# Ten filler matmuls in the second chunk's first step, and the first chunk's keys projected one step earlier and partly copied by ScalarE's queue

## The chip, the cores and the metric

The kernel runs as one program on the 8 cores of one Trainium2 chip. The batch has four sequences; two cores share each. The time is that of the slowest core in microseconds (us) of device time, as the median of several runs. An execution under the hardware profiler gives the traces read here.

## The reference

Three residual layers follow each other on x (4 x 512 x 128), each behind a layer norm: a Mamba block (a state-space scan), an attention block (causal self-attention, then cross-attention to 154 context tokens) and a mixture of 8 experts of which each token takes one. All in float32.

```python
def step(h, inp):                       # 512 times, over the tokens
    dt_t, B_t, C_t, x_t = inp
    dA = jnp.exp(dt_t[..., None] * A)
    dBx = dt_t[..., None] * B_t[:, None, :] * x_t[..., None]
    h = dA * h + dBx                    # 256 channels x 16 states
    return (h, jnp.sum(h * C_t[:, None, :], axis=-1))
y = (ys.transpose(1, 0, 2) + xc * Dp) * silu(z)
x = x + mamba(layernorm(x))             # y @ W_out
h = mha(layernorm(x), causal=True)      # 16 heads of 8
x = x + mha(h, ctx, ctx, causal=False)
x = x + moe(layernorm(x))               # top 1 of 8
```

## The kernel before, in words

Each core computes 256 of the 512 tokens of a sequence. For those it runs the scan over all 512 tokens before and including its own, in two chunks of 256 tokens (the first chunk is masked out on a core that has the first half of the tokens), and then attention and experts for its own chunk only. Keys and values of the self-attention are needed from both chunks.

All five engines have their own program, written out by hand in the order in which the instructions run; semaphores join them. In the code `pe` is TensorE, `act` ScalarE, `dve` VectorE, `pool` GpSimd, and `sp` SyncE, which issues every DMA of this kernel. An instruction that waits holds up everything behind it on its engine.

**The scan.** The 16 states are taken in 8 pairs; a step is named (chunk, pair), (0, 0) to (1, 7), and `order` lists them. In a step TensorE spreads the pair's C over 128 partitions (`spread_c`, L1274) and turns the pair's scaled input into PSUM (`drive`, L1256, transposes, three steps ahead). VectorE scans (`scan`, L933), then multiplies the states with the spread C (`weigh`, L953). TensorE sums the weighed states over the pairs in one PSUM bank (`sum_states`, L1289); of the first pairs GpSimd adds a half (L536), which TensorE adds in at the end (`add_pool_sum`, L1296). `spread_c` of a step waits until the step before is weighed. A chunk ends with the gating (`gate_y`, VectorE L962), the output projection (`project_out`, L1308), the residual, and the next norm.

**Fillers.** `keep_busy(n, bank)` (L1166) issues n matmuls of a 128x512 operand of zeros in bf16 into a PSUM bank that nobody reads at that time. They wait for nothing, and the kernel has them in many places.

**The first chunk's keys.** As soon as chunk 0 is normalised and turned, ScalarE copies it out of PSUM (`axnt_copy`, L723), and TensorE projects its keys (`project_kv(0)`, L1334) in step (1, 5), behind that step's sums. ScalarE adds the bias twice: once as the bf16 first part (`first_part`, L719) and once in float32 (L770). GpSimd splits off two more bf16 parts (`first_key_parts`, L560 to L564). Each of the three parts is copied by three DMAs into `k_stack`, the stack of keys of all heads (`stack`, L386), nine copies in all, on SyncE's queue; the first part's wait for `part0` and for GpSimd's zeroing of the stack (`low_rows`), the others for GpSimd's split (`k0_split`). The second chunk's keys and the queries do not go by DMA: TensorE picks the heads' rows (L1411, L1420, L1424) and ScalarE and VectorE write them into the stacks (L789, L791, L1051). The first `max_self` (L1437) waits for the nine copies, for the pads, for the context's values and for those writes; 32 row maxima follow, then the scores.

The kernel's step (1, 0) has no sums: that step's `continue` leaves them to step (1, 1).

Of the kernel before, what the change touches and what calls it, by code (L numbers as in the profile page):

```python
# [18 lines left out]
CH = NQ  # L19
# [14 lines left out]
PARTS = 3  # L34
# [57 lines left out]
def decoder_kernel(nc, x, ctx_tokens, w_in_d, cw_row, w_xp_d, w_bc_d, w_dt_d, cols_d, rows_d, mats_d, w1_d, w2_d, b2_d, out):  # L92
    ctx = ExitStack()
    with ctx:
# [302 lines left out]
        @block.sync  # L397
        def _(sp):
            xt = x.rearrange("(t p) d -> p t d", p=P)
            sp.dma_start(x_tok[:, 0:CT, :], xt[:, 0:CT, :]).then_inc(x_in[0], 16)  # L400
            sp.dma_start(w_in[:, 0:DI], w_in_d[:, 0:DI]).then_inc(w_x_in, 16)
            sp.dma_start(taps_in[:, :], cw_row.rearrange("(a p) -> a p", p=P)).then_inc(taps_from, 16)
            sp.dma_start(cols[:, :], cols_d).then_inc(cols_in, 16)
            sp.dma_start(x_tok[:, CT:T, :], xt[:, CT:T, :]).then_inc(x_in[1], 16)
            sp.dma_start(w_in[:, DI:2 * DI], w_in_d[:, DI:2 * DI]).then_inc(w_z_in, 16)
            sp.dma_start(w_xp[:, :, :], w_xp_d.rearrange("(d p) e -> p d e", p=P)).then_inc(w_xp_in, 16)
            sp.dma_start(w_bc[:, :, :], w_bc_d.rearrange("(d p) e -> p d e", p=P)).then_inc(w_xp_in, 16)
            sp.dma_start(w_dt[:, :], w_dt_d).then_inc(w_xp_in, 16)
            sp.dma_start(mats[:, :], mats_d).then_inc(mats_in, 16)
            sp.dma_start(rows[:, :], rows_d.partition_broadcast(P)).then_inc(rows_in, 16)  # L410
            sp.dma_start(ctok[:, 0, :], ctx_tokens[0:P, :]).then_inc(ctx_in, 16)
            sp.dma_start(ctok[0:SK - P, 1, :], ctx_tokens[P:SK, :]).then_inc(ctx_in, 16)

            sp.wait_ge(consts.sem, consts.at("pad_row"))
            sp.dma_start(k_stack[PAD_ROW:PAD_ROW + 1, :, 0:CH], pad_row).then_inc(pad_in, 16)
            sp.dma_start(w1[:, :, :], w1_d).then_inc(ffn_in, 16)
            sp.dma_start(w2[:, :, :, :], w2_d).then_inc(ffn_in, 16)
            sp.dma_start(b2r[:, :], b2_d).then_inc(ffn_in, 16)

            for j in range(PARTS):  # L420
                stack(sp, "k0", j, k_stack[:, :, 0:CH])
            for j in range(PARTS):
                stack(sp, "k2", j, k2_stack[:, :, 0:SK])
            for g in range(G):
                sp.wait_ge(nm_sb.sem, nm_sb.at(g))
                sp.dma_start(q_stack[NM_ROW:KEXP, GH * g:GH * (g + 1), :], nmT[:, g, :]).then_inc(nm_in[g], 16)
            for a in range(2):
                sp.wait_ge(nm2_sb.sem, nm2_sb.at(a))
                sp.dma_start(q2_stack[NM_ROW:KEXP, a * H // 2:(a + 1) * H // 2, :], nmT2[:, a, :]).then_inc(nm2_in[a], 16)
            for t in range(CT):  # L430
                sp.wait_ge(ye_acc.sem, ye_acc.at((E - 1, t)))
                sp.dma_start(out[tile(t), :], acc[:, t, :]).then_inc(stored, 16)
            sp.wait_ge(stored, CT * 16)
# [183 lines left out]
        def _(act):  # L617
# [13 lines left out]
            def a_rstd_of(c):  # L631
                ts = slice(CT * c, CT * (c + 1))
                rstd(a_rstd, lambda s: (c, s), a_stat, a_stat.at((c, "ag1")), ars[:, ts], amv[:, ts, 1])
# [120 lines left out]
            for s in order:  # L754
                if nxt(*s, DA_RING):
                    decays(*nxt(*s, DA_RING))
                if s == (0, 3):
                    ut_copy1()
                if nxt(*s, SCALE_AHEAD):
                    scale_turned(*nxt(*s, SCALE_AHEAD))  # L760
                if s == (0, 2):
                    first_decays()
                if s == (1, 3):
                    a_rstd_of(0)
                if s == (1, 4):
                    axnt_copy(0)
                if s == (1, 5):
                    first_part("k0", ps[:, 7, 256:512], "bk1")
                    act.wait_ge(dt1_sb.sem, dt1_sb.at("dt"))
                    k0_sb.by(nc.scalar.activation(rest["k0"][:, :], ps[:, 7, 256:512], ACT.Identity, bias=col("bk1")), "k0")  # L770
            a_rstd_of(1)
            ctx_copy()
            axnt_copy(1)
# [383 lines left out]
        def _(pe):  # L1157
# [5 lines left out]
            def keep_busy(n, bank):  # L1163

                for _ in range(n):
                    mm(ps[:, bank, :], busy[:, 0:P], busy[:, :], start=True, stop=True)  # L1166
# [99 lines left out]
            def spread_c(c, p):  # L1266
                bc_ready(c)
                if c_bank(c, p) != c_bank(0, 0):
                    pe.wait_ge(scanned.sem, scanned.at((c, PAIRS - 2)))
                elif back(c, p):  # L1270
                    pe.wait_ge(weighed.sem, weighed.at(back(c, p)))
                for n in range(2):
                    at = N + 2 * p + n
                    last = mm(ps[:, c_bank(c, p), chunk(n)], select[:, at:at + 1].to_broadcast([PARTS * 2 * N, P]), bcs[:, c, :], start=True, stop=True)  # L1274
                c_ps.by(last, (c, p))
# [53 lines left out]
            def project_kv(c):  # L1329
                pe.wait_ge(axnt.sem, axnt.at(c))  # L1330
                if c:
                    pe.wait_ge(k0_sb.sem, k0_sb.at("k0"))
                    proj_ps.by(mm(ps[:, 0, 0:NQ], mat("wq1"), axnT[:, chunk(c)], start=True, stop=True), "q")
                proj_ps.by(mm(ps[:, 7, 256:512], mat("wk1"), axnT[:, chunk(c)], start=True, stop=True), f"k{c}")  # L1334
                if c:
                    project_v(c)
# [21 lines left out]
            for s in order:  # L1358
                if nxt(*s, 2):
                    spread_c(*nxt(*s))  # L1360
                if s == (1, 5):
                    spread_c(*order[-1])
                if nxt(*s, 3):
                    drive(*nxt(*s, 3))
                if s == (0, 2):
                    turn_u(1)
                if s == (1, 0):
                    continue
                if s == (1, 1):
                    sum_states(1, 0)  # L1370
                if s == (1, 4):
                    keep_busy(3, 7)
                if s == (1, 5):
                    keep_busy(2, 1)
                if s[1] == (5 if s[0] else 6):
                    add_pool_sum(s[0])
                sum_states(*s)
                if s[1] == 3:
                    add_dp(s[0])
                if s == (1, 1):  # L1380
                    project_out(0)
                if s == (1, 4):
                    turn_xn(0)
                if s == (1, 5):
                    project_kv(0)
            keep_busy(3, 1)
            project_out(1)
            project_v(0)
# [334 lines left out]
```

## Time and profile before

| | us |
|---|---|
| median of 3 runs | 207.69 (207.68 to 208.83) |
| profiled execution | 209.15 |
| its span, slowest core (core 0) | 207.0 |
| spans of all cores | 202.9 to 207.0 |
| TensorE busy, core 0 | 181.6 (88%) |
| VectorE, ScalarE, GpSimd busy | 124.6, 117.1, 54.0 |

The span is the time from a core's first to its last instruction; 2.15 us of the profiled execution lie around it. Times of the trace count from the start of each core's span. A row names engine, line, operation and tiles (output <- inputs), the number of instructions merged in it, and in brackets how long the engine had idled before it and what ended that. "issue" there means that nothing on an engine that the profile sees ended it. PE is TensorE, DVE VectorE, ACT ScalarE, POOL GpSimd, SPq the queue of SyncE. A float32 matmul shows as two passes, so that one instruction of the program can be two in the trace.

### The profile page before, as it was taken

What the parts mean: (1) busy time and instruction counts of PE and PEld (TensorE: products, weight loads), DVE (VectorE), ACT (ScalarE), POOL (GpSimd) and SP (SyncE); (2) the same over time, 40 slices, a digit from 0 to 9 for tenths busy, and PEclk for the clock granted to TensorE, in tenths of its full rate; (3) what the DMA queues carried; (4) which work ended last, traced back from release to release, by engine and by line L of the source; (5) the groups of instructions that cost most, each with busy time, mean ns of one, the idle gap of its engine ahead of it and who ended that gap; (6) DMA issues with size and microseconds to landing.
All of it is one profiled execution on the core that took longest, in us unless ns stands there. A gap on an engine that the chain in (4) does not pass through costs nothing.

```text
span 207.0 us, 3418 instructions; the slowest of 8 cores (202.9 to 207.0 us)
## 1 busy us (share of the span) xinstructions
PE 181.6 (88%) x1223; PEld 113.7 (55%) x1232; DVE 124.6 (60%) x236; ACT 117.1 (57%) x252; POOL 54.0 (26%) x94
## 2 busy tenths in 40 slices
PE   7899886796949869997998999988899879999994
PEld 2545664464626644555664555433444456799994
DVE  3696499999999599445779881112791234121212
ACT  3478899999667040135784757713616632545360
POOL 6394557994726363305000000000000000000000
PEclk9999999999995999999999999999999999999999
DMA  3940996000000000266200000000000000000000
GB/s 77 199 141 2 294 291 234 0 0 0 3 0 0 0 0 3 35 55 53 46 0 2 3 1 1 3 0 0 3 2 2 3 0 0 3 0 0 0 5 25
DMA packets 5289, 7.71 MB, mean 37 GB/s; under 512 B 2239, under 2 KB 4889, under 8 KB 4889
## 3 DMA queue, kind: packets, MB, share of 16 engines
q1 hardware_dynamic: 5273, 7.49, 15.4%
q8 instruction: 10, 0.16, 0.3%
q14 instruction: 6, 0.05, 0.1%
HBM read 6.36 MB, written 0.13 MB: 31 GB/s over the span
## 4 chain that ended last, share of the span: by engine, by line
PE 52%; DVE 16%; issue 6%; ACT 3%; POOL 1%; DVEq 0%; POOLq 0%; ACTq 0%
PE ps L1636 7%; PE ps L1629 7%; PE ps L1289 5%; PE ps L1166 4%; DVE negm L1059 3%; DVE wy L953 3%; PE ps L1479 3%; PE ps L1411 3%; PE ps L1437 2%; PE ps L1487 2%; PE ps L1467 2%; PE ps L1256 2%; DVE hs L933 2%; PE ps L1424 1%; DVE negm L1104 1%
## 5 line engine op out<-in xcount | busy, mean ns | idle before, releaser
L933 DVE TENSOR_TENSOR_SCAN hs<-dA,ps 128x1024 f32<-128x1024 f32 x16 | 36.4, 2277 | 2.9 <-PE ps L1256 2.9
L701 ACT ACTIVATE dA<-dts,a_neg 128x255 f32<-128x255 f32 x64 | 27.1, 496 | 4.8 <-DVE hs L933 4.3
L1166 PE MATMUL ps<-busy 128*128 128x512 bf16 x98 | 27.9, 408 | 1.8 <-DVE dA L880 1.2
L1289 PE MATMUL ps<-wy,ident 128*128 128x512 f32 x42 | 22.1, 637 | 0.0
L1059 DVE TENSOR_REDUCE negm<-ps 128x1 f32<-128x384 f32 (+1 forms) x32 | 18.6, 619 | 5.2 <-PE ps L1438 4.9
L862 ACT ACTIVATE wy<-ps,cols 128x256 f32<-128x256 f32 x32 | 13.0, 468 | 13.1 <-PE ps L1636 11.4
L953 DVE TENSOR_TENSOR wy<-hs,ps 128x1024 f32<-128x1024 f32 x16 | 19.2, 1206 | 0.0
L820 ACT ACTIVATE hs<-ps 128x896 f32<-128x896 f32 x16 | 14.6, 915 | 7.0 <-PE ps L1467 6.9
L1256 PE MATMUL ps<-ident,hs 128*128 128x128 f32 x128 | 17.7, 282 | 0.5 <-POOL hs L511 0.5
L511 POOL TENSOR_TENSOR hs<-uT,bt 128x512 f32<-128x512 f32 x16 | 16.5, 1039 | 5.4 <-DVE uT L1024 4.7
L1166 PEld LDWEIGHTS ps<-busy 128*128 128x128 bf16 x107 | 10.4, 102 | 11.9 <-issue 3.9
L1636 PEld LDWEIGHTS ps<-w,wy 128*128 128x128 f32 x128 | 16.3, 192 | 0.8 <-issue 0.2
L1636 PE MATMUL ps<-w,wy 128*128 128x128 f32 x128 | 16.5, 276 | 0.0
L1152 DVE SCALAR_TENSOR_TENSOR late<-ps,wte,late 128x128 f32<-128x128 f32 x16 | 4.9, 347 | 19.2 <-PE ps L1636 19.2
L1629 PE MATMUL ps<-late,w 128*128 128x256 f32 x64 | 16.1, 382 | 0.0
L1256 PEld LDWEIGHTS ps<-ident,hs 128*128 128x128 f32 x128 | 15.4, 146 | 1.3 <-POOL hs L511 0.7
L1274 PE MATMUL ps<-bcs,select 96*128 96x256 bf16 x32 | 6.1, 278 | 11.0 <-DVE wy L953 10.9
L689 ACT ACTIVATE hs<-uT,bt 128x256 f32<-128x256 f32 x32 | 14.2, 496 | 0.6 <-DVE uT L1024 0.6
L1077 DVE COPY spa<-ps 128x256 f32<-128x256 f32 x8 | 3.4, 424 | 15.8 <-PE ps L1586 9.3
L1274 PEld LDWEIGHTS ps<-bcs,select 96*128 96x128 bf16 x32 | 2.3, 97 | 18.9 <-issue 18.8
L1437 PE MATMUL ps<-k_stack,q_stack 89*128 89x384 bf16 (+1 forms) x32 | 10.3, 356 | 1.8 <-issue 1.4
L1629 PEld LDWEIGHTS ps<-late,w 128*128 128x128 f32 x64 | 11.2, 191 | 1.1
(238 smaller groups left out, 303.0 us busy)
## 6 DMA issues: line engine op xcount, KB each, us to landing
w<-in_w SPq DMA_DIRECT2D x2, 2048.0 KB
mats<-in_mats SPq DMA_DIRECT2D x1, 1028.0 KB, 8.3
k_stack<-parts_k SPq DMA_DIRECT2D x9, 64.0 KB
k_stack<-parts_k SPq DMA_DIRECT2D x9, 38.5 KB
x_tok<-in_x SPq DMA_DIRECT2D x2, 128.0 KB, 3.1
w_in<-in_w_in SPq DMA_DIRECT2D x2, 128.0 KB, 3.3
rows<-in_rows SPq DMA_DIRECT2D x1, 196.0 KB, 8.3
out_x<-late SPq DMA_DIRECT2D x2, 64.0 KB, 1.6
```

The costliest lines, as they stand in the source:

```text
L511: scaled_sb[0].by(pool.tensor_tensor(scaled(p)[:, 0, :, :], uT[:, c, 0, :].unsqueeze(1).to_broadcast([P, 2, DI]), bt[:, c, p, 0, :].unsque ...
L701: last = nc.scalar.activation(dA[:, order.index((c, p)) % DA_RING, d, n, 1:CH], dts[:, c, d, 1:CH], ACT.Exp, scale=a_neg[:, d, 2 * p + n:2 ...
L820: probs.by(nc.scalar.activation(pth[:, h % PT_RING, :], psf[:, at:at + CAUSAL], ACT.Exp, scale=SCALE), h)
L933: scanned.by(nc.vector.tensor_tensor_scan(states, dA[:, k % DA_RING, :, :, :].rearrange("p d n t -> p (d n t)"), driven, 0.0, ALU.mult, AL ...
L953: weighed.by(nc.vector.tensor_tensor(wy[:, k % W_RING, :, :, :].rearrange("p d n t -> p d (n t)"), hs[:, p, :, :, :].rearrange("p d n t -> ...
L1059: s_max.by(nc.vector.tensor_reduce(negm[:, h // GH, i, h % GH:h % GH + 1], ps[:, n % MAX_RING, 0:CH + P * (i + 1)].unsqueeze(1), AX.X, ALU ...
L1166: mm(ps[:, bank, :], busy[:, 0:P], busy[:, :], start=True, stop=True)
L1256: last = mm(ps[:, drive_bank(p) + d, at:at + P], scaled(p)[:, t, n, tile(d)], ident[:, :], start=(t == 1 and n == 0), stop=(t == 0 or c == ...
L1289: last = mm(two(ps[:, 5, :]), ident[:, :], wy[:, order.index((c, p)) % W_RING, :, n, :], start=(p == 0 and n == 0), stop=(p == PAIRS - 1 a ...
L1437: mm(ps[:, n % MAX_RING, 0:w], q_stack[0:KMAX, h, tile(i)], k_stack[0:KMAX, h, 0:w], start=True, stop=False)
L1629: up_ps.by(mm(ps[:, n // 2 % 4, chunk(n % 2)], w1[:, e, tile(f)], fxnT[:, :], start=True, stop=True), (e, f))
L1636: last = mm(ps[:, 4 + e % 2, tile(t)], h1[:, (e * FC + f) % H1_RING, tile(t)], w2[:, e, f, :], start=(f == 0), stop=(f == FC - 1))
```

## The change

Three edits. Ten fillers in bank 7 stand at the end of step (1, 0) on TensorE, behind the drive of step (1, 3). The projection of the first chunk's keys moves up within step (1, 5), from behind its sums to behind the spreading for the last pair. The three copies of the keys' first part are issued by ScalarE, behind its two bias additions, and no longer by SyncE, whose loop over the parts begins at 1.

```diff
@@ -417,7 +417,7 @@
             sp.dma_start(w2[:, :, :, :], w2_d).then_inc(ffn_in, 16)
             sp.dma_start(b2r[:, :], b2_d).then_inc(ffn_in, 16)
 
-            for j in range(PARTS):
+            for j in range(1, PARTS):
                 stack(sp, "k0", j, k_stack[:, :, 0:CH])
             for j in range(PARTS):
                 stack(sp, "k2", j, k2_stack[:, :, 0:SK])
@@ -768,6 +768,7 @@
                     first_part("k0", ps[:, 7, 256:512], "bk1")
                     act.wait_ge(dt1_sb.sem, dt1_sb.at("dt"))
                     k0_sb.by(nc.scalar.activation(rest["k0"][:, :], ps[:, 7, 256:512], ACT.Identity, bias=col("bk1")), "k0")
+            stack(act, "k0", 0, k_stack[:, :, 0:CH])
             a_rstd_of(1)
             ctx_copy()
             axnt_copy(1)
@@ -1360,11 +1361,13 @@
                     spread_c(*nxt(*s))
                 if s == (1, 5):
                     spread_c(*order[-1])
+                    project_kv(0)
                 if nxt(*s, 3):
                     drive(*nxt(*s, 3))
                 if s == (0, 2):
                     turn_u(1)
                 if s == (1, 0):
+                    keep_busy(10, 7)
                     continue
                 if s == (1, 1):
                     sum_states(1, 0)
@@ -1381,8 +1384,6 @@
                     project_out(0)
                 if s == (1, 4):
                     turn_xn(0)
-                if s == (1, 5):
-                    project_kv(0)
             keep_busy(3, 1)
             project_out(1)
             project_v(0)
```

On TensorE, steps (1, 0) and (1, 1): `busy` is the operand of the fillers, `select` with `bcs` the spreading of C, `hs` with `ident` the drive, `wy` with `ident` the sums, `yz` the output projection. Before:

```order
L1274 MATMUL ps<-bcs,select 128x256 x2
L1256 MATMUL ps<-ident,hs 128x128 x8
L1274 MATMUL ps<-bcs,select 128x256 x2
L1256 MATMUL ps<-ident,hs 128x128 x8
L1289 MATMUL ps<-wy,ident 128x512 x2
L1308 MATMUL ps<-mats,yz 128x128 x4
```

Now:

```order
L1275 MATMUL ps<-bcs,select 128x256 x2
L1257 MATMUL ps<-ident,hs 128x128 x8
L1167 MATMUL ps<-busy 128x512 x10
L1275 MATMUL ps<-bcs,select 128x256 x2
L1257 MATMUL ps<-ident,hs 128x128 x8
L1290 MATMUL ps<-wy,ident 128x512 x2
L1309 MATMUL ps<-mats,yz 128x128 x4
```

The ten fillers stand between the drive and the next spreading of C; all other rows keep their order (the lines count one more).

On TensorE, steps (1, 4) to (1, 7): `axnT` with `mats` is the projection of the keys, `ysum` GpSimd's sum. Before:

```order
L1289 MATMUL ps<-wy,ident 128x512
L1161 MATMUL ps<-ident,xc 128x128 x2
L1274 MATMUL ps<-bcs,select 128x256 x4
L1166 MATMUL ps<-busy 128x512 x2
L1296 MATMUL ps<-ysum,ident 128x512
L1289 MATMUL ps<-wy,ident 128x512 x2
L1334 MATMUL ps<-axnT,mats 128x256
L1289 MATMUL ps<-wy,ident 128x512 x3
```

Now:

```order
L1290 MATMUL ps<-wy,ident 128x512
L1162 MATMUL ps<-ident,xc 128x128 x2
L1275 MATMUL ps<-bcs,select 128x256 x4
L1335 MATMUL ps<-axnT,mats 128x256
L1167 MATMUL ps<-busy 128x512 x2
L1297 MATMUL ps<-ysum,ident 128x512
L1290 MATMUL ps<-wy,ident 128x512 x5
```

The projection has passed two fillers, GpSimd's sum and the first two of the five sums.

On ScalarE, from the copy of the turned tokens to the next norm, with the semaphores that each row waits for. Now:

```order
L723 COPY axnT<-ps 128x256 [waits axnt_ps]
L719 ACTIVATE parts_k<-ps,cols 128x256 [waits proj_ps]
L770 ACTIVATE spa<-ps,cols 128x256 [waits dt1_sb]
L386 DMA k_stack<-parts_k 8x16x256 [waits low_rows,part0]
L386 DMA k_stack<-parts_k 8x16x256 x2
L623 ACTIVATE ars<-amv,eps 128x2 [waits a_stat]
L625 ACTIVATE ars<-ars 128x2 [waits a_rstd]
```

On SyncE, behind the loads of the experts, now:

```order
L418 DMA b2r<-in_b 8x128
L386 DMA k_stack<-parts_k 8x16x256 [waits k0_split]
L386 DMA k_stack<-parts_k 8x16x256 x2
L386 DMA k_stack<-parts_k 8x16x256 [waits k0_split]
L386 DMA k_stack<-parts_k 8x16x256 x2
L386 DMA k_stack<-parts_k 8x16x154 [waits part0]
```

The first two of the `DMA` rows on ScalarE are new there, between the bias addition (L770) and the norm's statistics (L623); the same two stood on SyncE, with the same waits, ahead of the rows shown, whose first is now at once one that waits for GpSimd's split.

## Rows read from the trace of the kernel before

**Rows 1.** Cores: span in us, mean granted TensorE clock (1.000 is 2.4 GHz).

```profile
core 0: 207.0 us, clock 0.984
...
core 3: 202.9 us, clock 1.000
...
core 5: 204.8 us, clock 0.990
```

**Rows 2.** The page: granted TensorE clock in 40 slices, core 0.

```profile
PEclk9999999999995999999999999999999999999999
```

**Rows 3.** Windows, core 0: stretch, length, busy time by engine, granted clock, DMA share, GB/s.

```profile
62.00:64.00 2.00, 1.79 (x9) 1.76 (x10) 2.00 (x2) 1.42 (x4) 1.86 (x2) 0.50 0.00 0
```

**Rows 4.** Timeline, core 0, TensorE: start, duration, engine, line, operation, tiles, [idle before].

```profile
62.21 0.59 PE L1274 MATMUL ps<-bcs,select 96*128 96x256 bf16 x2 [2.89 <-DVE wy L953]
...
64.30 3.62 PE L1289 MATMUL ps<-wy,ident 128*128 128x512 f32 x4
```

**Rows 5.** The same, core 3.

```profile
57.86 1.04 PE L1256 MATMUL ps<-ident,hs 128*128 128x128 f32 x8
61.79 0.38 PE L1274 MATMUL ps<-bcs,select 96*128 96x256 bf16 x2 [2.89 <-DVE wy L953]
...
62.88 1.88 PE L1289 MATMUL ps<-wy,ident 128*128 128x512 f32 x4
...
73.18 0.38 PE L1274 MATMUL ps<-bcs,select 96*128 96x256 bf16 x2 [1.66 <-DVE wy L953]
```

**Rows 6.** Timeline, core 3, VectorE: a scan and the last gating.

```profile
58.19 2.27 DVE L933 TENSOR_TENSOR_SCAN hs<-dA,ps 128x1024 f32<-128x1024 f32 x1
...
83.20 0.69 DVE L962 TENSOR_TENSOR yz<-ps,sz 128x512 f32<-128x512 f32 x1 [1.63 <-PE ps L1289]
```

**Rows 7.** The same, core 0.

```profile
58.60 2.28 DVE L933 TENSOR_TENSOR_SCAN hs<-dA,ps 128x1024 f32<-128x1024 f32 x1
...
86.32 0.69 DVE L962 TENSOR_TENSOR yz<-ps,sz 128x512 f32<-128x512 f32 x1 [1.64 <-PE ps L1289]
```

**Rows 8.** Timeline, core 0: from the tokens' copy to the first maximum.

```profile
79.31 0.37 ACT L723 COPY axnT<-ps 128x256 f32<-128x256 f32 x1 [4.51 <-PE ps L1161]
...
79.67 0.60 PE L1274 MATMUL ps<-bcs,select 96*128 96x256 bf16 x4 [0.40 <-DVE wy L953]
...
83.11 0.59 PE L1334 MATMUL ps<-axnT,mats 128*128 128x256 f32 x2
...
84.12 0.47 ACT L770 ACTIVATE spa<-ps,cols 128x256 f32<-128x256 f32 x1
84.25 6.03 SPq L386 DMA_DIRECT2D k_stack<-parts_k  x9
...
89.52 0.29 ACT L623 ACTIVATE ars<-amv,eps 128x2 f32<-128x2 f32 x1 [4.94 <-DVE amv L889]
...
96.05 0.75 DVE L1051 TENSOR_SCALAR k_stack<-ps,ones_k 96x512 bf16<-96x512 f32 x1 [1.15 <-PE ps L1411]
...
98.03 0.32 PE L1437 MATMUL ps<-k_stack,q_stack 89*128 89x384 bf16 x1 [1.36 <-issue]
```

**Rows 9.** DMA issues (count, KB each), and windows of core 0, last column GB/s.

```profile
k_stack<-parts_k SPq DMA_DIRECT2D x9, 64.0 KB
...
90.00:91.00 1.00, 0.61 (x4) 0.26 (x3) 0.61 (x3) 0.38 (x3) 0.00 (x0) 1.00 0.66 44
...
94.00:95.00 1.00, 0.86 (x12) 0.42 (x10) 0.90 (x4) 0.90 (x3) 0.28 (x1) 1.00 0.64 44
```

**Rows 10.** Timeline, core 3: the last key write and the first maximum.

```profile
92.93 0.75 DVE L1051 TENSOR_SCALAR k_stack<-ps,ones_k 96x512 bf16<-96x512 f32 x1 [1.15 <-PE ps L1411]
...
93.96 0.32 PE L1437 MATMUL ps<-k_stack,q_stack 89*128 89x384 bf16 x1 [0.41 <-DVE k_stack L1051]
```

**Rows 11.** Timeline, core 0, TensorE: ten fillers in a row, early and late.

```profile
1.19 4.45 PE L1166 MATMUL ps<-busy 128*128 128x512 bf16 x10 [1.19 <-DVE dA L880]
...
153.16 2.32 PE L1166 MATMUL ps<-busy 128*128 128x512 bf16 x10
```

## The prediction

> **What bounds the kernel now.** I read the spans and clocks of the cores first, because the time is that of the slowest of eight. They differ by 4 us, and with them the mean granted clock of TensorE: core 3 has 1.000 and 202.9 us, core 5 0.990 and 204.8, core 0 0.984 and 207.0 [rows 1]. The other five fall into these groups: two more like core 0, two more like core 5, one more like core 3. The page shows where: the granted clock dips in one slice of the forty, the thirteenth [rows 2], and the stretch from 62 to 64 us of core 0 has 0.50, the 1.2 GHz level [rows 3]. Core 0's mean of 0.984 over 207.0 us makes about 6.6 us at half speed, core 5's 0.990 about 4.
>
> What stands ahead of the dip is the same on core 0 and core 3. TensorE runs the spreading of C and the drive of a pair, then idles for 2.89 us until VectorE has weighed a pair, in the second chunk's first step [rows 4, 5]. On core 0 the four sum matmuls that follow take 3.62 us, on core 3 1.88 [rows 4, 5]: the half clock makes the same work about twice as long. So TensorE, which had slack here, becomes what VectorE waits for. From the scan that begins beside this idle time to the last gating of the mixer, core 3 needs 83.20 - 58.19 = 25.01 us [rows 6], core 0 86.32 - 58.60 = 27.72 us [rows 7]. **The dip costs core 0 2.71 us.** The remaining 0.41 us at the scan's start (58.60 against 58.19) is older than the dip.
>
> I then followed the chain of waits from the gating to the first self-attention maximum. On core 0 VectorE writes its share of the key stack until 96.05 + 0.75 = 96.80 us, and TensorE starts only at 98.03, its wait put down to "issue", that is to nothing on an engine [rows 8]. In the code the one late thing left in that wait is the copies of the first chunk's keys: nine transfers of 64 KB [rows 9], issued from 84.25 us over 6.03 us [rows 8]. They land at 98.0 at the latest, 13.8 us after the first issue. On core 3 the same distance, from VectorE's write (92.93 + 0.75) to TensorE (93.96), is 0.28 us [rows 10]. **The late keys cost core 0 about 1 us** more than core 3. Behind that point both have the same left: 207.0 - 98.03 = 109.0 and 202.9 - 93.96 = 108.9 us. The 4.1 us between the spans are thus 0.4 at the start, 2.7 of clock and 0.95 of keys.
>
> **The fillers.** Ten matmuls of 128x512 in bf16 are added behind the drive of step (1, 0), where TensorE has nothing else. A run of ten elsewhere takes 2.32 us at the full clock, and 4.45 us at the program's start [rows 11], where I read the doubled time as the half clock, though the page's clock row shows none there. On core 3 they would run from 57.86 + 1.04 = 58.90 to 61.2 us, and the next needed matmul starts at 61.79 [rows 5]. At the full clock they therefore cost nothing: the idle 2.89 us cover them with 0.6 us to spare. If that cover were gone, every us of overrun would stand ahead of the spreading, drive and sums that VectorE needs.
>
> What they buy: the idle stretch shrinks from 2.89 to about 0.6 us. The next longest idle time of this stage, 1.66 us, is followed on core 3 by no dip [rows 5], and nowhere else does the page's clock row fall [rows 2]. I take it that the clock stays at 2.4 GHz on all cores. The term is 2.71 us on core 0, the slowest. Its lower bound is 0 (the clock falls all the same), its upper about the 2.71, as core 3 shows what is left without any dip.
>
> **The projection that moves.** The matmul of the first keys starts on core 0 at 83.11; it moves ahead of two fillers, the pool sum and the sums of step (1, 5), to right behind the spreading, which ends at 79.67 + 0.60 = 80.27 [rows 8], so 2.8 us earlier. TensorE is busy without a gap from 79.67 to the last sums, so order alone neither adds nor saves there: what stood ahead of the projection begins 0.43 to 0.59 us later, the later sums where they did. The moved matmul waits for ScalarE's copy of the normalised tokens, which ends at 79.31 + 0.37 = 79.68 [rows 8], 0.6 us before it is asked for. Were it late, everything behind on TensorE would be late by the same amount. Direct cost: 0.
>
> **The copies.** ScalarE's two bias additions end at 84.12 + 0.47 = 84.59 [rows 8] and move with the matmul to 81.8. The three copies of the first part are then issued there instead of on SyncE at 84.25: 2.4 us earlier. Nine issues took 6.03 us, so three hold ScalarE for about 2 us; its next instruction comes at 89.52 after 4.94 us of idling [rows 8], so nothing behind is held up, even at twice that price. SyncE loses three issues and its six others no longer queue behind them; they wait for GpSimd's split, which starts from the same bias addition and so also moves 2.8 us up, and runs beside VectorE's last weighings instead of behind them. I take the landing as moving by 2.4 us: 13.8 us after the first issue is then 95.6 on core 0's scale, 1.2 us ahead of the end of VectorE's write. Half of the 2.4 would do. The gain is the wait that is left over: at most 98.03 - 96.80 = 1.23 us, at least 1.23 - 0.28 = 0.95 if core 3's 0.28 is a handover that stays. I take 1.1. Next behind it is VectorE's write itself, so nothing more comes from still earlier copies.
>
> Here the trace is weighed against a rule that speaks against this half of the change. The window from 90 to 91 us moves 44 GB/s, with these copies alone in flight, and that from 94 to 95, the same [rows 9]; nine times 64 KB at 44 GB/s are 13.1 us, which fits the 13.8. The Trainium skill ("DMA: Bandwidth & Descriptors", section "Why small descriptors are slow (HBM only)") says that copies between SBUF and SBUF do not suffer from small pieces and reach 78% of the peak with 128-byte packets. By its 435 GB/s that would be an estimated 1.7 us for all nine, so the keys would be in by 92 us, the wait would be another's, and this term 0; the measured rate is an eighth of that, and I go by the row.
>
> **Sum.** 2.71 + 1.1 = 3.8 us off core 0: 207.0 becomes 203.2, with core 3 at 202.7 beside it. The profiled execution took 209.15 us, 2.15 around its span; it would become 205.3. The median of the runs shown is 207.69, 1.46 below the profiled one. I take the median's runs to lose the same 3.8 us and forecast **203.9 us**. If they are quicker because their cores were hit less by the dip, up to 1.46 us less is to be had: 205.3.
>
> **Rivals.**
> - *The clock still dips on some core, for the shorter stretch.* For: some 0.6 us of the idle time stay, and how long the dip lasts differs from core to core; against: 1.66 us of idling without a dip. One core like core 5: 204.8 - 202.9 = 1.9 us, of which up to 1.2 was the keys; take 1.2: 205.1 (204.6 to 205.8). Chance 0.12.
> - *TensorE's wait is not for the keys.* By the rule of the Trainium skill quoted above this is what would be found. Then only the clock pays: 207.69 - 2.71 = 205.0. For: no row names the copies as the releaser; against: the wait falls on core 3 to 0.28 with all else equal from the gating on. Chance 0.04.
> - *Fillers do not hold the clock at all*, because something else lowers it. Then only the keys pay: 206.6. For: two cores idled as long and were not throttled; against: on the six others the dip comes at this place and no other. Chance 0.05.
> - *Slower: the clock falls before or as the fillers start.* They then take 4.45 us in a gap of 2.89, so the spreading for the next weighing, the drive and the sums come 1.56 us late on a path that has become TensorE's. 207.69 - 1.1 + 1.56 = 208.2. It decides itself at fillers longer than 2.89 us. If the half speed also lasts as much longer as it did once, another 2.71: 210.9. Against: the clock is full on every core when the gap starts. Chance 0.05.
>
> **Numbers.** The forecast has 0.74. A change of under 1% can hardly be told from none here; 1% of 207.69 is 2.1 us, so faster means under 205.6 and slower over 209.8. Faster: 0.74 + 0.04 + two thirds of 0.12 = 0.86. Within 1%: a third of 0.12, the 0.05, and 0.03 of the last rival: 0.12. Slower: 0.02. The range reaches down to 203.0 (the keys' upper bound, 0.13 us more, and some 0.8 of the 1.15 us by which the runs shown, 207.68 to 208.83, differ) and up to 205.8, the end of the first rival; it leaves out the last two rivals, 0.10, and some tails.
>
> **What would show it.** Right: all eight cores with a mean clock near 1.000 and spans within 0.5 us of each other, about 202.5 to 203.2; the matmul behind the fillers still released by VectorE, at most 0.7 us idle; gating 25.0 us after the scan on every core; first maximum at most 0.28 us after VectorE's key write. Wrong: a slice of clock at 0.5; a spreading that starts late behind fillers; the moved projection waiting for ScalarE's copy; ScalarE's normalisation statistics waiting behind its copies; the first maximum still waiting for "issue". The number fails without a step failing if the median's runs had a smaller dip than the profiled one.

## The result and the profile after

The changed kernel takes **205.18 us** (median of 4 runs, 204.82 to 205.56). The kernel before took 208.1 in the same session (4 runs, 207.68 to 208.83), so the ratio is 0.9845, 95% interval 0.9801 to 0.9889. The forecast was 203.9 us, its range 203.0 to 205.8: faster, as said, but by 2.9 us and not by 3.8. In a few executions of the experiments below, four of the eight cores ran at a lower clock than the other four; medians and ratios leave those executions out.

The spans and clocks of the cores, after (those of before are [rows 1]):

```profile
core 0: 202.5 us, clock 1.000
core 1: 202.7 us, clock 1.000
core 2: 203.4 us, clock 0.992
core 3: 203.1 us, clock 0.992
...
core 6: 202.2 us, clock 1.000
```

The eight spans lie between 202.2 and 203.4 us, where they lay between 202.9 and 207.0. Two cores still have a clock below 1. The clock row of the page (core 2, 40 slices) says where:

```profile
PEclk9997999999999999999999999999999999999999
```

The thirteenth slice, where core 0 of before dipped [rows 2], is full. The fourth is not: another dip, in the mixer's opening, of which the profile before showed nothing.

**The gap.** TensorE on core 0, start, duration, line, tiles, idle time before; to be held against [rows 4]:

```profile
57.66 1.06 PE L1257 MATMUL ps<-ident,hs 128*128 128x128 f32 x8
58.56 2.32 PE L1167 MATMUL ps<-busy 128*128 128x512 bf16 x10
61.53 0.38 PE L1275 MATMUL ps<-bcs,select 96*128 96x256 bf16 x2 [0.64 <-DVE wy L954]
...
62.62 1.88 PE L1290 MATMUL ps<-wy,ident 128*128 128x512 f32 x4
```

The fillers run at the full clock (2.32 us), the matmul behind them is still released by VectorE, 0.64 us of idling are left, and the four sums take 1.88 us instead of 3.62. VectorE on core 0, a scan and the last gating, against [rows 7]:

```profile
57.92 2.28 DVE L934 TENSOR_TENSOR_SCAN hs<-dA,ps 128x1024 f32<-128x1024 f32 x1
...
82.95 0.69 DVE L963 TENSOR_TENSOR yz<-ps,sz 128x512 f32<-128x512 f32 x1 [1.64 <-PE ps L1290]
```

25.03 us from one to the other, where it was 27.72. The traces of all eight cores give the same: from the preceding scan to the gating 29.16 to 29.17 us on each, against 29.16 and 29.17 on the two undipped cores of before and 30.3 to 31.9 on the others.

**The keys.** Core 0, from the projection to the first maximum, against [rows 8]:

```profile
75.94 0.37 ACT L723 COPY axnT<-ps 128x256 f32<-128x256 f32 x1 [4.51 <-PE ps L1162]
...
76.73 0.60 PE L1335 MATMUL ps<-axnT,mats 128*128 128x256 f32 x2
...
77.74 0.47 ACT L770 ACTIVATE spa<-ps,cols 128x256 f32<-128x256 f32 x1
77.87 2.52 ACTq L386 DMA_DIRECT2D k_stack<-parts_k  x3
80.81 1.03 POOL L560 TENSOR_TENSOR spa<-spa,parts_k 128x256 f32<-128x256 f32 x1 [4.95 <-DVE wy L954]
...
82.33 4.08 SPq L386 DMA_DIRECT2D k_stack<-parts_k  x6
...
86.15 0.29 ACT L623 ACTIVATE ars<-amv,eps 128x2 f32<-128x2 f32 x1 [7.94 <-DVE amv L890]
...
92.69 0.75 DVE L1052 TENSOR_SCALAR k_stack<-ps,ones_k 96x512 bf16<-96x512 f32 x1 [1.16 <-PE ps L1412]
...
93.58 0.32 PE L1438 MATMUL ps<-k_stack,q_stack 89*128 89x384 bf16 x1 [0.28 <-DVE k_stack L1052]
```

The first maximum starts 93.58 - 93.44 = 0.14 us behind VectorE's write, with that write as its releaser; before it was 1.23 us with "issue". On all eight cores the wait is 0.14 to 0.15 us; before, it was 0.28 to 1.49. When the copies move, the windows of core 0 show (last columns: DMA share, GB/s):

```profile
79.00:80.00 1.00, 1.00 (x4) 0.46 (x3) 1.00 (x2) 0.00 (x0) 0.00 (x0) 1.00 0.25 66
...
89.00:90.00 1.00, 1.00 (x9) 0.95 (x9) 0.42 (x2) 0.84 (x2) 0.00 (x0) 1.00 0.62 44
90.00:91.00 1.00, 1.00 (x9) 0.59 (x8) 1.00 (x5) 0.40 (x2) 0.00 (x0) 1.00 0.03 2
```

The first three move from 79 us on, the six others stop at 90, 7 us behind the gating. Behind the first maximum, 108.9 to 109.0 us are left in both kernels, on every core.

One thing in these rows is not as I had said: GpSimd's split (L560) starts at 80.81 us, 2.6 us behind ScalarE's addition, with VectorE's last weighing as its releaser.

### The profile page after: what moved, and what is told of

It reads as the page before. It is cut to its first block, busy times and chain, and to the rows that moved or that the text cites. A ratio compares the mean times of both kernels' runs of the same rounds, so it can differ in the third digit from the quotient of the medians.

```text
span 203.4 us, 3437 instructions; the slowest of 8 cores (202.2 to 203.4 us)
## 1 busy us (share of the span) xinstructions
PE 181.3 (89%) x1232; PEld 113.1 (56%) x1242; DVE 124.4 (61%) x236; ACT 117.2 (58%) x252; POOL 54.4 (27%) x94
## 4 chain that ended last, share of the span: by engine, by line
PE 49%; DVE 17%; issue 7%; ACT 3%; POOL 1%; DVEq 0%; POOLq 0%; ACTq 0%
PE ps L1637 7%; PE ps L1630 7%; PE ps L1167 4%; PE ps L1290 4%; DVE hs L934 4%; DVE negm L1060 3%; PE ps L1480 3%; PE ps L1412 3%; PE ps L1438 2%; DVE wy L954 2%; PE ps L1488 2%; PE ps L1468 2%; PE ps L1425 1%; DVE negm L1105 1%; PE ps L1494 1%
## 5 line engine op out<-in xcount | busy, mean ns | idle before, releaser
L1167 PE MATMUL ps<-busy 128*128 128x512 bf16 x107 | 29.3, 397 | 2.0 <-DVE dA L881 1.2
L863 ACT ACTIVATE wy<-ps,cols 128x256 f32<-128x256 f32 x32 | 13.1, 468 | 13.0 <-PE ps L1637 11.3
L1290 PE MATMUL ps<-wy,ident 128*128 128x512 f32 x42 | 20.2, 593 | 0.0
L1167 PEld LDWEIGHTS ps<-busy 128*128 128x128 bf16 x117 | 11.4, 102 | 13.2 <-issue 4.2
L1257 PE MATMUL ps<-ident,hs 128*128 128x128 f32 x128 | 16.9, 273 | 0.5 <-POOL hs L511 0.5
L1257 PEld LDWEIGHTS ps<-ident,hs 128*128 128x128 f32 x128 | 14.5, 141 | 1.4 <-POOL hs L511 0.7
```

The costliest lines, as they stand in the source:

```text
L1257: last = mm(ps[:, drive_bank(p) + d, at:at + P], scaled(p)[:, t, n, tile(d)], ident[:, :], start=(t == 1 and n == 0), stop=(t == 0 or c == ...
L1290: last = mm(two(ps[:, 5, :]), ident[:, :], wy[:, order.index((c, p)) % W_RING, :, n, :], start=(p == 0 and n == 0), stop=(p == PAIRS - 1 a ...
```

## The experiments

All times in us; "wait" is the time from the end of VectorE's key write to the start of the first maximum, lowest and highest of eight cores; "gap" counts the cores whose clock fell at the gap at 62 us, in the profiled execution. Each ratio is to the kernel before on the same chip, whose median was 208.36 for the first four, 208.47 for the next four, 208.06 for three more and 208.12 for the last; it is a ratio of means, so it differs a little from that of the medians.

| kernel | median | ratio, 95% interval | wait | gap |
|---|---|---|---|---|
| fillers alone | 206.54 | 0.9923, 0.9896 to 0.9950 | 0.47 to 1.14 | 0 |
| early keys alone | 207.07 | 0.9940, 0.9919 to 0.9960 | 0.14 to 0.15 | 7 |
| both, all copies on SyncE | 205.39 | 0.9858, 0.9833 to 0.9883 | 0.15 | 0 |
| fillers, ScalarE's queue, keys late | 206.26 | 0.9901, 0.9881 to 0.9921 | 0.53 to 1.55 | 0 |
| five fillers | 205.98 | 0.9880, 0.9859 to 0.9901 | 0.15 | 0 |
| twenty fillers | 207.02 | 0.9930, 0.9907 to 0.9953 | 0.14 to 0.15 | 0 |
| changed, two more fillers in the opening | 205.37 | 0.9850, 0.9829 to 0.9872 | 0.14 to 0.15 | 0 |
| changed, beside the three above | 205.95 | 0.9869, 0.9849 to 0.9889 | 0.14 to 0.15 | 0 |
| opening fillers and reordering | 205.63 | 0.9890, 0.9858 to 0.9922 | 0.14 to 0.15 | 0 |
| opening fillers, again | 205.09 | 0.9856, 0.9833 to 0.9879 | 0.14 to 0.15 | 0 |
| changed, beside these two | 205.33 | 0.9869, 0.9846 to 0.9893 | 0.14 to 0.15 | 0 |
| GpSimd's split sooner | 205.74 | 0.9874, 0.9803 to 0.9945 | 0.15 | 0 |

### The fillers alone

```diff
  (the kernel before)
                 if s == (1, 0):
+                    keep_busy(10, 7)
                     continue
```

> The kernel before plus the ten fillers alone; the keys stay late and on SyncE. Theory: the fillers alone take the dip away on every core, and each core still waits at its first self-attention maximum for the keys, as the core before without a dip did (0.28 to 0.6 us from the end of VectorE's write to TensorE's start, against 0.15 in the changed kernel). Then all granted clocks are about 1.000 at the gap, the scan-to-gating distance is 25.0 us on all cores, the slowest span is 0.2 to 0.6 us over the changed kernel's 202.7 to 203.4, and the time 205.3 to 205.9 us. Rival 1 (the earlier keys take part in holding the clock): a dip on some cores, time 206.5 or more. Rival 2 (the keys' wait was only a consequence of the dip, cores that are out of step): wait 0.15 us on all cores and the time 205.1 us, the changed kernel's own.

206.54 us. No core dips at the gap, and on every core the wait stays. The longest is core 7's; here VectorE's write and the first maximum, on a core whose clock is full throughout:

```profile
92.60 0.75 DVE L1051 TENSOR_SCALAR k_stack<-ps,ones_k 96x512 bf16<-96x512 f32 x1 [1.15 <-PE ps L1412]
...
94.48 0.32 PE L1438 MATMUL ps<-k_stack,q_stack 89*128 89x384 bf16 x1 [1.26 <-issue]
```

The fillers do the whole work on the clock at the gap, and the late keys are a loss of their own: rivals 1 and 2 fall. My time (205.3 to 205.9) was too low. I had taken the wait as 0.28 to 0.6 us, and it is 0.47 to 1.14; besides, cores 3 and 5 dip in the opening of the mixer, and core 3 is the slowest.

### The early keys alone

```diff
  (the changed kernel)
                 if s == (1, 0):
-                    keep_busy(10, 7)
                     continue
```

> The changed kernel without its ten fillers: the keys are early and on ScalarE's queue, the 2.89 us of idling are back. Theory: the dip is back on five or six of the eight cores (scan-to-gating up to 27.7 us), the first maximum starts about 0.15 us after VectorE's write on every core, dipped or not; span of the slowest core 204.5 to 206, time 206.6 to 207.7 us, that is 0.4 to 1.5 us under the kernel before. Rival (the earlier projection, which closes other idle time, is enough for the clock): all cores at 1.000, time 205.1 us. Rival 2 (the wait belonged to the dip, not to the keys): no gain over the kernel before on the cores that dip, 208.1 us.

207.07 us. With the fillers gone, seven cores fall to the half clock at 61.2 to 62.7 us, and the wait is 0.15 us on each of them all the same. TensorE on core 0, which dips, and then on core 6, which alone does not:

```profile
61.68 0.58 PE L1275 MATMUL ps<-bcs,select 96*128 96x256 bf16 x2 [2.89 <-DVE wy L954]
62.06 1.91 PE L1257 MATMUL ps<-ident,hs 128*128 128x128 f32 x8
63.77 2.30 PE L1290 MATMUL ps<-wy,ident 128*128 128x512 f32 x4
```

```profile
61.38 0.38 PE L1275 MATMUL ps<-bcs,select 96*128 96x256 bf16 x2 [2.81 <-DVE wy L954]
61.60 1.04 PE L1257 MATMUL ps<-ident,hs 128*128 128x128 f32 x8
62.48 1.88 PE L1290 MATMUL ps<-wy,ident 128*128 128x512 f32 x4
```

Both rivals fall. The drive is the clearest row: 1.91 us at half clock, 1.04 at full. On the same chip the fillers alone took 1.82 us off the median, the early keys alone 1.29, and both together (the next kernel) 2.97: nearly the sum of 3.11.

### Both, with all nine copies on SyncE

```diff
  (the changed kernel)
-            for j in range(1, PARTS):
+            for j in range(PARTS):
                 stack(sp, "k0", j, k_stack[:, :, 0:CH])
...
-            stack(act, "k0", 0, k_stack[:, :, 0:CH])
```

> The changed kernel with all nine key copies back on SyncE's queue; projection early, fillers in. Theory: what counts is when the first part is there, not which queue moves it, as SyncE has issued its first three before GpSimd's second part is ready (GpSimd starts at 80.8 us on core 0, 3 us behind ScalarE's bias addition). The three copies start at about 78 us, the six others at about 82.4 us, the last transfer ends at about 90 us as in the changed kernel, some 3 us before VectorE's write; time 205.1 us, the same within 0.2. Rival (ScalarE's queue is what makes them early, as two queues move at once): the copies are busy to about 92 us or more, the first maximum starts later than 0.2 us after VectorE's write, time 205.4 to 206.2 us.

205.39 us, 0.1 over what I had expected and near the low end of the rival's time; but the rival's sign, a wait over 0.2 us, is not there: the wait is 0.15 us on all cores. ScalarE's addition and SyncE's issues on core 0:

```profile
78.28 0.47 ACT L770 ACTIVATE spa<-ps,cols 128x256 f32<-128x256 f32 x1
78.41 8.36 SPq L386 DMA_DIRECT2D k_stack<-parts_k  x9
```

SyncE starts as soon as ScalarE would have, and the last of the 512-byte packets ends 7.0 to 7.5 us behind the gating, as in the changed kernel (6.9 to 7.5). ScalarE's queue is not needed; the theory holds.

### ScalarE's queue without the earlier projection

```diff
  (the kernel before, with the ten fillers)
-            for j in range(PARTS):
+            for j in range(1, PARTS):
                 stack(sp, "k0", j, k_stack[:, :, 0:CH])
...
+            stack(act, "k0", 0, k_stack[:, :, 0:CH])
             a_rstd_of(1)
```

> The kernel before plus the fillers and ScalarE's queue for the first part; the projection stays behind the sums. Theory: a second queue adds little, because the nine copies share the same transfer engines and only the six on SyncE start a little sooner: the last transfer ends 11 to 11.7 us after the gating as in the kernel before without a dip, and the wait behind VectorE's write stays at 0.2 to 0.6 us; time 205.3 to 205.9 us. Rival (the queue is what was short: two queues move at once): the copies end 2 us or more sooner, the wait falls to 0.15 us, time 205.1 us.

206.26 us, 0.4 above my upper end, and the wait is 0.53 to 1.55 us: no better than with the fillers alone. Core 4, issues, write and first maximum:

```profile
80.87 2.53 ACTq L386 DMA_DIRECT2D k_stack<-parts_k  x3
82.62 4.08 SPq L386 DMA_DIRECT2D k_stack<-parts_k  x6
...
92.67 0.75 DVE L1052 TENSOR_SCALAR k_stack<-ps,ones_k 96x512 bf16<-96x512 f32 x1 [1.15 <-PE ps L1413]
...
94.96 0.32 PE L1439 MATMUL ps<-k_stack,q_stack 89*128 89x384 bf16 x1 [1.68 <-issue]
```

All nine are issued by 86.7 us, as early as nine in a row on SyncE (80.80 + 6.04 = 86.84 on core 7 of the fillers alone), and the packets still end 8.9 to 9.7 us behind the gating (8.9 to 9.6 there). So the issuing is not what is short; the nine transfers, of 64 KB each, take some 10 us between them whoever issues them. That is what the Trainium skill says ("DMA: Bandwidth & Descriptors", section "Issuing engines are not separate DMA queues"): transfers from several engines end up on the same 16 transfer engines, and a second issuing engine saves only the time of issuing. The trace agrees: from first to last packet the nine take 9.7 to 10.4 us here and 9.6 to 10.2 with SyncE alone.

### Five fillers, and twenty

```diff
  (the changed kernel)
-                    keep_busy(10, 7)
+                    keep_busy(5, 7)         # and in the other kernel: keep_busy(20, 7)
```

> The changed kernel with five fillers in the gap instead of ten. They take about 1.2 us from 58.6 us on, and leave some 1.75 us of idling before the next needed matmul at 61.5 us, instead of 0.64. Theory: this is as short as the 1.66 us that the kernel before bore elsewhere without a dip, so the clock stays full at the gap on all cores; time 205.2 to 205.4 us as with ten. Rival (what is left idle still lets the clock fall on some cores, so that nearly the whole gap has to be filled): dips of 1.3 to 2.7 us on some cores, time 206.2 to 207.2 us, near that of the kernel with early keys and no fillers (207.07 us).

205.98 us, against 205.95 for ten fillers on the same chip. Both are over my 205.2 to 205.4: the changed kernel's median was 205.18, 205.95 and 205.33 in three sessions, so only times taken side by side are compared. TensorE on core 3, where 1.81 us of idling are left, and no core dips at the gap:

```profile
58.82 1.24 PE L1167 MATMUL ps<-busy 128*128 128x512 bf16 x5
61.87 0.38 PE L1275 MATMUL ps<-bcs,select 96*128 96x256 bf16 x2 [1.81 <-DVE wy L954]
```

Five are enough in this execution, and the other three have no core with a mean clock under 0.989: the rival falls, and not the whole gap has to be filled. Fewer than five were not tried.

> The changed kernel with twenty fillers in the gap: about 4.5 us at full clock against a gap of 2.96 us (58.56 to 61.53 us on core 0). Theory: the matmuls behind them come about 1.6 us late, and since the path has become TensorE's there, 1.0 to 1.6 us of it reach the gating: 26.0 to 26.6 us from the scan instead of 25.0, time 206.2 to 206.8 us. Rival (TensorE has slack in the steps behind the gap too, so that the delay is caught up): time 205.3 us, the cover is worth more than the gap. Second rival (a long run of fillers lowers the clock by itself): fillers at 0.45 us each, time over 208 us.

207.02 us, 0.2 over my range and 1.07 more than with ten. TensorE on core 3, and VectorE's next step:

```profile
58.97 4.48 PE L1167 MATMUL ps<-busy 128*128 128x512 bf16 x20
63.28 0.38 PE L1275 MATMUL ps<-bcs,select 96*128 96x256 bf16 x2
```

```profile
58.41 2.27 DVE L934 TENSOR_TENSOR_SCAN hs<-dA,ps 128x1024 f32<-128x1024 f32 x1
...
64.58 0.17 DVE L941 TENSOR_TENSOR ps<-ps,carried 128x4 f32<-128x4 f32 x1 [0.52 <-PE ps L1257]
...
84.50 0.69 DVE L963 TENSOR_TENSOR yz<-ps,sz 128x512 f32<-128x512 f32 x1 [1.63 <-PE ps L1290]
```

The spreading no longer has an idle time ahead of it, VectorE waits 0.52 us for the drive, which it does not with ten, and the gating comes 26.09 us behind the scan instead of 25.03, as expected. Once the cover is used up, then, fillers cost; within it they are free. They stay at 0.22 us each: a long run of them does not lower the clock.

### The opening

Two cores of the changed kernel dipped at 17.8 us. TensorE on core 2, where the second row of projections takes 2.02 us (1.10 on core 0, which does not dip):

```profile
15.36 1.10 PE L1229 MATMUL ps<-xdbl,w_dt 64*128 64x256 f32 x4 [0.49 <-ACT sz L737]
16.39 1.06 PE L1218 MATMUL ps<-w_xp,xc 128*128 128x16 f32 x8
17.38 1.55 PE L1205 MATMUL ps<-xc,w_xp 128*64 128x256 f32 x4
18.87 2.02 PE L1208 MATMUL ps<-xc,w_bc 128*96 128x256 f32 x4
```

```diff
  (the changed kernel)
             project_x(0)
+            keep_busy(2, 0)
             project_dt(0)
```

> The changed kernel with two more fillers in the opening, in the idle 0.49 us between the first chunk's projections and the one for dt (14.7 to 15.2 us on core 0). In most profiled executions so far one or two of the eight cores showed the clock at half from 17.6 to 18.3 us on, which cost those cores 0.6 to 0.9 us. Theory: the idle time ahead lets it fall; with it filled no core dips in the opening, and the slowest span falls to that of cores without a dip, 202.7: time 204.8 to 205.0 us against 205.2 to 205.4. The two fillers cost 0 to 0.1 us by themselves. Rival (the low point is the eight narrow matmuls of 16 columns and what is behind them, not this gap): dips as before, 205.2 to 205.4 us.

> The changed kernel itself, again, on the same chip as the three others, as their measure: 205.2 to 205.4 us, no dip at the gap at 62 us on any core, and zero to two cores with a dip in the opening.

205.37 us against 205.95 for the changed kernel beside it; both are over what I had expected, 204.8 to 205.0 and 205.2 to 205.4. The mean clock is near 0.992 on 2 of the 40 cores (5 executions of 8), where it is on 13 of 40 in the changed kernel. The two fillers stand in the idle time (core 0) and end before the next matmul is released:

```profile
14.42 0.59 PE L1167 MATMUL ps<-busy 128*128 128x512 bf16 x2
15.07 1.10 PE L1229 MATMUL ps<-xdbl,w_dt 64*128 64x256 f32 x4
```

I then ran it again, beside one that also moves the narrow matmuls:

```diff
  (the kernel with two more fillers in the opening)
             project_dt(0)
-            project_b(0)
             project_x(1)
+            project_b(0)
```

The order of the events in the projections' semaphore, further up in the kernel, is changed to match.

> The changed kernel with two more fillers in the opening, once more on the same chip as its neighbours, because it was 0.58 us under the changed kernel with ranges that nearly touch (205.10 to 205.67 against 205.50 to 206.07 us). Theory: the difference holds, 0.3 to 0.7 us, with at most one core in two executions that shows a mean clock of 0.992, against one to six in each of the changed kernel's. Rival (it was chance): within 0.2 us.

> The changed kernel with the two fillers of the opening, and with the first chunk's eight narrow matmuls (16 columns, for B) moved behind the second chunk's projections, so that the wide matmuls follow each other without them in between. Theory: the filled 0.49 us of idling are what counts and the narrow matmuls matter little; as with the two fillers alone, 205.4 us, 0.5 us under the changed kernel. What the narrow matmuls give is used by ScalarE behind its copy of the second chunk's projection, at 19.3 us on core 0 of the changed kernel, and moves by at most 0.2 us. Rival (the narrow matmuls are part of the low stretch): the last cores that dip in the opening do so no more, 204.9 to 205.2 us. Rival on the other side: the dip only moves behind them, to 20 us, where TensorE idles for 0.73 us; 205.9 us or more.

> The changed kernel itself, as the measure of the two others on the same chip: 205.2 to 206.0 us, with one to six cores of mean clock 0.992 in each execution.

Again the opening's fillers are ahead, 205.09 against 205.33 for the changed kernel; the 0.24 us between them lie between the theory's 0.3 and the rival's 0.2. The reordering took 205.63 and gives nothing that can be seen (three of its six executions took 206.1 to 206.3 us with one or two cores near 0.992, three 204.9 to 205.1 with none; its profiled execution is one without, so where its dips lie and why they cost more stays open). With the opening's fillers 2 and 3 of 40 cores are near 0.992, against 13 and 7 of 40 beside them, and in the two profiled executions no core dips at 17.8 us, where one to three cores do in the three of the changed kernel. So the dips probably become fewer; the gain, 0.58 and 0.24 us, is smaller than the width of either ratio's interval and is not shown.

### GpSimd's split sooner

```diff
  (the changed kernel)
             def add_states(c, p):
+                if not POOL_SUMS[c, p]:
+                    return
                 pool.wait_ge(weighed.sem, weighed.at((c, p)))
```

> The changed kernel, with GpSimd no longer waiting for the weighings of steps in which it adds nothing. In the changed kernel its split of the first keys starts at 80.81 us on core 0, 2.6 us behind ScalarE's addition, with its wait put down to VectorE's last weighing; in the program it is such empty waits that stand ahead of it on GpSimd's queue. Theory: the split starts at once behind ScalarE's addition, about 4.6 us ahead of the last gating instead of 2.1, and SyncE's six copies about 2.5 us sooner; the last transfer ends 1 to 2.5 us earlier than 7.0 to 7.5 us after the gating. The time stays 205.2 to 205.9 us, as the first maximum already waits for VectorE's write and not for the copies. Rival (the copies still are what ends last, hidden in the 0.15 us handover): the first maximum starts earlier after VectorE's write, time down by 0.1 us or more. Rival on the other side: GpSimd's split now runs beside VectorE's last weighings and slows them; gating later by 0.2 us or more. If the split does not start sooner, the reading of the wait is wrong.

205.74 us; with its interval that is not to be told from the changed kernel. Core 0, ScalarE's and SyncE's issues and the split:

```profile
77.66 2.52 ACTq L386 DMA_DIRECT2D k_stack<-parts_k  x3
78.08 0.67 POOL L562 TENSOR_TENSOR spa<-spa,parts_k 128x256 f32<-128x256 f32 x1 [2.42 <-ACT spa L772]
...
79.24 4.08 SPq L386 DMA_DIRECT2D k_stack<-parts_k  x6
```

The split now starts with ScalarE's addition, 4.7 us ahead of the gating instead of 2.1, and the last packet ends 5.8 to 6.9 us behind the gating instead of 6.9 to 7.5: about 1 us sooner, the low end of what I expected, though SyncE's six are issued 2.9 us sooner. The wait stays 0.15 us and the first maximum 10.62 us behind the gating, to a hundredth as in the changed kernel. So the reading of the wait was right (GpSimd waited for weighings of which it adds nothing), and nothing more is to be had from earlier copies.

## Why the prediction was right, and where it missed

**The clock: right at the gap.** Fillers alone take the dip away, their removal brings it back on seven of eight cores. They cost nothing in their cover (0.64 us left, 0.6 was said), and the 0.64 and even the 1.81 us that remain don't lower the clock.

**The projection: right.** It starts directly behind the spreading and is not held up; ScalarE's copy ends at 76.31, 0.42 us before it starts.

**The copies: right in size, wrong in two of the steps.** The wait was the keys, and the term is 1.23 - 0.14 = 1.09 us on core 0 (1.1 was said). But (1) I let GpSimd's split move up 2.8 us with the addition that feeds it. Relative to the gating it moved from 1.48 to 2.14 us ahead, 0.66 us, since its own queue still waited for VectorE's last weighing. A moved input does not move a step that has another wait ahead of it on its engine. (2) I counted on ScalarE's queue for the earlier issue of the first part; SyncE does as well. What made the keys early is the projection: three of nine transfers are through before the six others start.

**The rule weighed against the row: the row was right.** By it all nine copies would take 1.7 us, and the wait would be another's. They take about 10 us from first to last packet in every kernel where they go in a row, and the wait goes when they are earlier. Two things in that working don't hold, though. The 78% of that section of the Trainium skill is for a transfer of 1 MB between cores, and these are nine of 64 KB within one core. And 44 GB/s is not their mean rate: on core 0 of before the packets run from 85.62 to 95.81 us, 10.2 us at 58 GB/s, with 1.4 us ahead of them from the first issue and 2.2 us behind them to the first maximum. That nine at 44 GB/s come to 13.1 us, near the 13.8, was chance.

**The sum on the profiled execution: nearly.** 207.0 to 203.4, 3.6 of the 3.8 us; the profiled execution went from 209.15 to 205.56, for which 205.3 was said. What is missing is core 2's dip in the opening. I had read from one clock row that the clock falls nowhere else; it does, on some cores in most executions.

**The step that failed: "I take the median's runs to lose the same 3.8 us".** It made 203.9 out of 207.69. In every execution of every kernel here the time is 2.1 to 2.2 us above the slowest core's span. The runs of 207.68 and 207.69 thus had a slowest span near 205.5, not 207.0. And the 2.71 us that I took off them is the price of the longer of two kinds of dip. In the profiled execution of before the clock stays low for 6.8 us on cores 0, 1 and 4, for 3.4 us on cores 2, 5 and 7. Core 0 and core 2 from 60 to 70 us (the clock is the third value from the end):

```profile
60.00:70.00 10.00, 7.79 (x33) 5.65 (x34) 7.78 (x7) 5.00 (x12) 4.54 (x4) 0.66 0.00 0
...
60.00:70.00 10.00, 7.40 (x34) 5.26 (x34) 8.99 (x10) 5.00 (x12) 4.54 (x4) 0.83 0.00 0
```

From the scan to the gating the first three need 27.7 to 27.8 us and the others 26.2 to 26.5, so that a dip costs 2.7 us or 1.1 to 1.5. An execution of the kernel before that took 207.66 us in the experiments had 205.5 us and no mean clock below 0.991, so no dip of the longer kind; one of 208.87 had 206.7 and seven cores at 0.983. The fillers alone took 1.82 us off the median (1.6 by the ratio), where I had 2.71. The runs of 207.68 and 207.69 left no trace, so which of their dips and waits were smaller is not shown. The other reading stood in the text, as 205.3: what is left after the change is the span of a core without a dip, 202.1 to 203.0 in the four executions of the result, plus 2.15, wherever the run had started. By it 203.9 is out of reach, as no core of any kernel here was under 202.1.

**The rivals.** That the wait is not the keys' falls with the first two experiments, as does that fillers do not hold the clock; the slower case (fillers at 4.45 us in a gap of 2.89) with 2.32. The time is that of the first rival, 205.1, though its dip at the gap is not there: one elsewhere, which makes its core's scan 0.6 to 0.9 us late, is. The range reached up to 205.8 for that rival's sake, so that 205.18 lies inside it is partly luck.

Left open: why the early keys alone gave 1.29 us, the upper end of what their wait can give (0.28 to 1.49 us down to 0.15). In the profiled execution all seven dips at the gap are of the shorter kind, where three of six were of the longer before; in their 6 executions 9 of 48 cores had a mean clock near 0.983, against 42 of 112 in 14 executions of the kernel before. So part of it may be shorter dips. But nothing that this kernel moves on TensorE comes ahead of 76 us, so no run shows why they would be shorter; it may be chance. And what makes the clock fall in the opening on one core and not on its neighbour.

## What to carry to other kernels

Where the time is that of the slowest core and the cores differ by chance, forecast the changed kernel from the span of a core without a dip plus what lies around it; a loss read from the slowest core of one execution is not to be taken off the median of others. A gap in TensorE's work need not be filled whole to keep the clock, here five fillers in 2.89 us were enough; more are free up to the gap's length, and beyond it they cost (here 1.07 of the 1.5 us by which twenty overran). Transfers that share the transfer engines are made early by what feeds them, so start the first of them sooner, look at every wait ahead of the step that makes the others, and stop once another wait ends last.

## What the hardware showed beside that

**From the last packet to the first maximum some 2 us pass.** In the kernels in which the copies end last (the one before, the fillers alone, ScalarE's queue alone), TensorE starts 1.7 to 2.4 us behind the end of the last 512-byte packet on all 24 cores. A transfer is thus due about 2 us earlier than the DMA share of the windows suggests: in the changed kernel the packets end 3.0 to 3.5 us ahead of the end of VectorE's write, and only some 1 to 1.5 of that are to spare.

**GpSimd's subtraction slows beside one kind of VectorE instruction.** The first step of the split takes 0.67 us in the kernel before, and 0.67 beside VectorE's weighing, which has one input in PSUM (split sooner, 78.08 us). In the changed kernel it takes 1.03 (80.81 us, above), beside an addition of VectorE. All eight cores show the same three times. Core 0, the step before the change, and then that addition after it:

```profile
84.84 0.67 POOL L560 TENSOR_TENSOR spa<-spa,parts_k 128x256 f32<-128x256 f32 x1 [5.60 <-DVE wy L1038]
```

```profile
80.62 0.69 DVE L1039 TENSOR_TENSOR wy<-wy 128x512 f32<-128x512 f32 x1
```

That addition has both its inputs in SBUF. The Trainium skill ("GPSIMD Engine Reference", section "1. Specifications") says that GpSimd shares its way to SBUF with VectorE and is in conflict with VectorE instructions of two SBUF inputs. The trace agrees, at 0.36 us for this step.
